# One pass of the relative bias for two batch rows, a written-out attention loop and a first load in halves

### What does this kernel compute?

```python
attn = softmax(einsum('bhqd,bhkd->bhqk', q, k) * scale)      # 16 heads of 8 channels
idx = arange(seq_len)[:, None] - arange(seq_len)[None, :] + (seq_len - 1)
rel_bias = rel_bias_table[idx].transpose(2, 0, 1)[None]      # the table has 511 rows
attn = attn + rel_bias
out = einsum('bhqk,bhkd->bhqd', attn, v)
```

### What was edited?

- The value tile `vpg` has 32 columns a head, of which 9 were used. For groups 0 to 3 GpSimd now also copies the values of the same heads of the second batch row into columns 16 to 23. The one bias product then holds both rows' results; VectorE keeps the second row's in `bias_late`, in a tile that is free at that time, and adds it in groups 4 to 7.
- Groups 4 to 7 have no bias items (`RING_PLAIN`, 34 items), no bias load and no `vary` on GpSimd. The last group's ring holds the output alone.
- The loop over groups 0 to 5 is written out on all five engines.
- The first load comes in halves, one from SyncE's queue and one from ScalarE's. TensorE waits for the first weights by themselves. ScalarE runs one small activation as soon as the constants are there.

```diff
+RING_PLAIN = [item for item in RING if item[0] not in ("bias", "bias_turn")]
+RING_BEFORE_LAST = [item for item in RING_PLAIN if item[1] < 2]
+RING_LAST = [item for item in RING_PLAIN if item[1] < 1]
+RINGS = [RING] * NG + [RING_PLAIN] * (GROUPS - 2 - NG) + [RING_BEFORE_LAST, RING_LAST]
+LATE = 16
...
+        bias_late = oT[:, 1, 0:NG * TH * GW].rearrange("p (n t h d) -> p n t h d", n=NG, t=TH, h=GH)
...
-            sp.dma_start(x0[:, 0], x_tiles(x_in, 0)).then_inc(x_loaded[0], 16)
-            for dst, src in ((w_inT[:], w["w_inT"]), (w_gateT[:], w["w_gateT"]), (w_aT[:], rows_of(w["w_aT"])),
+            sp.dma_start(x0[:, 0, 0:TH], x_tiles(x_in, 0)[:, 0:TH]).then_inc(x_loaded[0], 16)
+            sp.dma_start(w_inT[:], w["w_inT"]).then_inc(w_in_loaded, 16)
+            for dst, src in ((w_gateT[:], w["w_gateT"]), (w_aT[:], rows_of(w["w_aT"])),
...
+                if G + 2 < NG:
                     sp.wait_ge(varying_ready, at(G, varying_ready, 2))
                     load_bias(G + 2)
...
             def v_copy(G, buf):
+                if G < NG:
+                    pool.tensor_copy(vpg[:, buf, :, :, LATE:LATE + HD], v_all[:, bass.ds(G + NG, 1), :, :]...)
                 pool.tensor_copy(vpg[:, buf, :, :, 0:HD], v_all[:, bass.ds(G, 1), :, :]...).then_inc(v_ready, 1)
...
-                pool.wait_ge(bias_loaded, at(G, bias_loaded, 32))
-                pool.tensor_tensor(pause[:], neghalf[:], neghalf[:], ALU.add)
-                vary(G + 1)
+                if G + 1 < NG:
+                    pool.wait_ge(bias_loaded, at(G, bias_loaded, 32))
+                    pool.tensor_tensor(pause[:], neghalf[:], neghalf[:], ALU.add)
+                    vary(G + 1)
...
+            act.dma_start(x0[:, 0, TH:NT], x_tiles(x_in, 0)[:, TH:NT]).then_inc(second_half_loaded, 16)
...
             act.wait_ge(consts, N_CONSTS)
+            act.activation(idle[:], tiny[:], ACT.Identity)
             act.wait_ge(w_small, 16 * 5)
...
                 for h in range(2):
+                    if (n, b, h) == (N_REC, 0, 1):
+                        dve.wait_ge(second_half_loaded, 16)
                     stats_half(n, b, src, h)
...
-                    dve.tensor_tensor(bias_tok[:], slot[:, 0, :].rearrange("p (t g v) -> p t g v", g=GH, v=VW)[:, :, :, 0:HD],
-                                      constant_part(G), ALU.add).then_inc(ring_emptied, 1)
+                    turned = slot[:, 0, :].rearrange("p (t g v) -> p t g v", g=GH, v=VW)
+                    dve.tensor_tensor(bias_late[:, G], turned[:, :, :, LATE:LATE + HD], constant_part(G + NG), ALU.add)
+                    dve.tensor_tensor(bias_tok[:], turned[:, :, :, 0:HD], constant_part(G), ALU.add).then_inc(ring_emptied, 1)
...
-                    dve.tensor_tensor(dst[:, 0:TH], dst[:, 0:TH], bias_tok[:], ALU.add)
+                    dve.tensor_tensor(dst[:, 0:TH], dst[:, 0:TH], bias_tok[:] if G < NG else bias_late[:, G - NG], ALU.add)
...
             def recurrent_in(b):
                 flip_norm(N_REC, b, "Trec")
-                pe.wait_ge(w_rec, 16 * 4)
+                pe.wait_ge(w_in_loaded, 16)
...
-            with pe.Fori(0, (GROUPS - 2) // BUFS) as i:
+            for i in range((GROUPS - 2) // BUFS):
                 for n in range(BUFS):
-                    round_(i * BUFS + n, n, RING)
+                    round_(i * BUFS + n, n, RINGS[i * BUFS + n])
```

More of the change, by code:

```diff
@@ L204 @@
 BIAS_AT = RING.index(("bias", 0, 0))
-RING_BEFORE_LAST = [item for item in RING if item[1] < 2]
-RING_LAST = [item for item in RING if item[1] < 1]
+RING_PLAIN = [item for item in RING if item[0] not in ("bias", "bias_turn")]
+RING_BEFORE_LAST = [item for item in RING_PLAIN if item[1] < 2]
+RING_LAST = [item for item in RING_PLAIN if item[1] < 1]
+RINGS = [RING] * NG + [RING_PLAIN] * (GROUPS - 2 - NG) + [RING_BEFORE_LAST, RING_LAST]
+RING_START = [len(RING_AHEAD) + sum(len(r) for r in RINGS[:G]) for G in range(GROUPS + 1)]
+LATE = 16
 TURN_STEP, LOGITS_STEP, X_STEP = 4, 5, 10
@@ L258, in build @@
         tiny = sb("tiny", [P, 1])
+        idle = sb("idle", [P, 1])
         zero_t = sb("zero_t", [P, NT])
@@ L355, in build @@
         w_small = sem("w_small")
+        w_in_loaded, second_half_loaded = sem("w_in_loaded"), sem("second_half_loaded")
         w_rec, w_mlp, w_ffn, w_att, bo2_ready, k_ones = (sem(n) for n in ("w_rec", "w_mlp", "w_ffn", "w_att", "bo2_ready", "k_ones"))
@@ L373, in build, with ring_at @@
         scores_filled, exp_done, pv_done, pv_out = sem("scores_filled"), sem("exp_done"), sem("pv_done"), sem("pv_out")
-        PER_GROUP = {ring_filled: len(RING), ring_emptied: len(RING), negmax_split: 1, scores_filled: STEPS * GH,
+        PER_GROUP = {negmax_split: 1, scores_filled: STEPS * GH,
                      exp_done: STEPS * GH, pv_done: STEPS, pv_out: 2, varying_ready: 1, v_ready: 1, negmax_loaded: 16 * NPART,
                      bias_loaded: 16}
-        AHEAD = {ring_filled: len(RING_AHEAD), ring_emptied: len(RING_AHEAD)}
-        RING_SHORT = len(RING) - len(RING_BEFORE_LAST)
         def at(G, s, k):
-            short = RING_SHORT if s in (ring_filled, ring_emptied) and isinstance(G, int) and G == GROUPS - 1 else 0
-            return G * PER_GROUP[s] + k + AHEAD.get(s, 0) - short
+            return G * PER_GROUP[s] + k
+        def ring_at(G, k):
+            return RING_START[G] + k
         def ring_slot(k):
             return slot_of(len(RING_AHEAD) + k)
+        out_slot = slot_of(1)
         def emptied(name):
@@ L470, in _ @@
             load_negmax(0, 0)
-            with sp.Fori(0, (GROUPS - 2) // BUFS) as i:
+            for i in range((GROUPS - 2) // BUFS):
                 for n in range(BUFS):
@@ L522, in v_copy @@
             def v_copy(G, buf):
+                if G < NG:
+                    pool.tensor_copy(vpg[:, buf, :, :, LATE:LATE + HD], v_all[:, bass.ds(G + NG, 1), :, :].rearrange("p o t (h d) -> p (o t) h d", d=HD))
                 pool.tensor_copy(vpg[:, buf, :, :, 0:HD], v_all[:, bass.ds(G, 1), :, :].rearrange("p o t (h d) -> p (o t) h d", d=HD)).then_inc(v_ready, 1)
@@ L564, in round_ @@
             def round_(G, n, left):
-                pool.wait_ge(ring_filled, at(G, ring_filled, BIAS_AT + 1))
-                pool.wait_ge(bias_loaded, at(G, bias_loaded, 32))
-                pool.tensor_tensor(pause[:], neghalf[:], neghalf[:], ALU.add)
-                vary(G + 1)
+                pool.wait_ge(ring_filled, ring_at(G, BIAS_AT + 1))
+                if G + 1 < NG:
+                    pool.wait_ge(bias_loaded, at(G, bias_loaded, 32))
+                    pool.tensor_tensor(pause[:], neghalf[:], neghalf[:], ALU.add)
+                    vary(G + 1)
                 if left >= 2:
@@ L572, in round_ @@
                 pool.drain()
-            with pool.Fori(0, (GROUPS - 2) // BUFS) as i:
+            for i in range((GROUPS - 2) // BUFS):
                 for n in range(BUFS):
@@ L740, in step @@
                     if h == GH - 2 and s == NT:
-                        act.wait_ge(ring_filled, at(G, ring_filled, 0))
+                        act.wait_ge(ring_filled, ring_at(G, 0))
                         take_pv(G, 0)
@@ L752, in _ @@
                 step(0, 0, s)
-            with act.Fori(0, (GROUPS - 2) // BUFS) as i:
+            for i in range((GROUPS - 2) // BUFS):
                 for n in range(BUFS):
@@ L1108, in round_items @@
                 for k, item in enumerate(items, first):
-                    dve.wait_ge(ring_filled, at(G, ring_filled, k + 1))
+                    dve.wait_ge(ring_filled, ring_at(G, k + 1))
                     empty(G, g, item, ring_slot(k))
@@ L1131, in attended @@
                 norm(N_FFN1, b, x)
-            with dve.Fori(0, (GROUPS - 2) // BUFS) as i:
+            for i in range((GROUPS - 2) // BUFS):
                 for n in range(BUFS):
-                    round_items(i * BUFS + n, n, RING)
+                    round_items(i * BUFS + n, n, RINGS[i * BUFS + n])
             round_items(GROUPS - 2, GROUPS - 2, RING_BEFORE_LAST[:-1])
@@ L1139, in _ @@
             round_items(GROUPS - 2, GROUPS - 2, RING_BEFORE_LAST[-1:], len(RING_BEFORE_LAST) - 1)
-            round_items(GROUPS - 1, GROUPS - 1, RING_LAST[:2])
             route(1, 0)
-            round_items(GROUPS - 1, GROUPS - 1, RING_LAST[2:], 2)
+            dve.wait_ge(ring_filled, ring_at(GROUPS - 1, 1))
+            empty(GROUPS - 1, GROUPS - 1, RING_LAST[0], out_slot)
             attended_out(1)
@@ L1257, in ffn @@
                         if (f, q) == (1, 1):
-                            pe.wait_ge(ring_emptied, at(GROUPS - 1, ring_emptied, len(RING_LAST)))
+                            pe.wait_ge(ring_emptied, ring_at(GROUPS - 1, len(RING_LAST)))
                             flip_norm(N_FFN1, 1, f"T{f}")
@@ L1303, in recurrent @@
                 xinT = rec[b][0]
+                pe.wait_ge(w_rec, 16 * 3)
                 for c in range(REC):
@@ L1407, in fill_round @@
             def fill_round(G, g, items, k):
```

(19 more changed lines are left out.)

### Where does the old version spend its time?

How to read it: one execution, slowest core, us unless ns; L and a number is a source line. 1 busy time by engine, 2 the same in 40 slices (tenths; PEclk the granted TensorE clock), 3 DMA queues, 4 the chain that set the end, 5 groups by cost and what they waited for, 6 DMA issues and landing times.

```text
span 731.0 us, 11045 instructions
## 1 busy us (share of the span) xinstructions
PE 676.8 (93%) x3458; PEld 279.1 (38%) x3458; DVE 533.7 (73%) x956; ACT 381.1 (52%) x687; POOL 104.7 (14%) x100
## 2 busy tenths in 40 slices
PE   7998899999987999999999899999999999988997
PEld 5453545444663522332332232322323322324443
DVE  5579878638799868868868668778688688308744
ACT  3734223324102257767767467667677577882231
POOL 5920211001046220020020020010200202002000
PEclk9999999999999999999999899999999999999999
DMA  8000000000313112012030120030120000000000
GB/s 258 3 0 0 2 0 1 1 0 6 120 66 114 59 48 76 6 55 67 19 98 12 32 96 1 25 100 1 38 87 3 1 0 2 2 1 0 1 29 29
DMA packets 21416, 26.64 MB, mean 36 GB/s; under 512 B 3312, under 2 KB 12016, under 8 KB 21360
## 3 DMA queue, kind: packets, MB, share of 16 engines
q1 hardware_dynamic: 20496, 25.39, 10.8%
q0 software_dynamic: 144, 0.52, 0.2%
q10 hardware_dynamic: 720, 0.00, 0.1%
HBM read 21.52 MB, written 4.19 MB: 35 GB/s over the span
## 4 chain that ended last, share of the span: by engine, by line
PE 70%; DVE 21%; ACT 3%; issue 2%; DVEq 1%; POOL 1%; DMA 1%; POOLq 0%; ACTq 0%
PE banks L1434 17%; PE banks L1357 15%; PE banks L1420 14%; DVE negmax L1034 7%; PE banks L1160 6%; PE banks L1238 4%; PE banks L1281 3%; PE banks L1371 3%; PE banks L1229 2%; DVE arena L892 2%; PE banks L1173 2%; ACT arena L737 1%; DVE arena L942 1%; DVE arena L894 1%; PE banks L1475 1%
## 5 line engine op out<-in xcount | busy, mean ns | idle before, releaser
L1034 DVE TENSOR_REDUCE negmax<-banks 128x1 f32<-128x1024 f32 x256 | 300.5, 1218 | 67.0 <-PE banks L1357 65.8
L737 ACT ACTIVATE arena<-banks 128x512 f32<-128x512 f32 x512 | 271.7, 601 | 143.9 <-PE banks L1420 140.3
L1357 PE MATMUL banks<-arena 72*128 72x512 bf16 x512 | 154.8, 384 | 15.7 <-DVE negmax L1034 15.2
L1420 PE MATMUL banks<-arena 75*128 75x512 bf16 x512 | 159.3, 382 | 6.3 <-ACT arena L737 3.1
L1434 PE MATMUL banks<-arena 128*32 128x512 f32 x1024 | 137.2, 608 | 0.7 <-ACT arena L737 0.7
L1357 PEld LDWEIGHTS banks<-arena 72*128 72x128 bf16 x512 | 36.4, 97 | 146.8 <-DVE negmax L1034 68.1
L1420 PEld LDWEIGHTS banks<-arena 75*128 75x128 bf16 x512 | 48.3, 98 | 93.6 <-ACT arena L737 47.6
L501 POOL TENSOR_TENSOR rstd<-veps,neghalf 128x4 f32<-128x4 f32 (+1 forms) x24 | 27.1, 1129 | 241.4 <-DVE veps L808 189.6
L1238 PE MATMUL banks<-arena,bT 128*128 128x512 f32 x128 | 60.1, 593 | 1.6 <-ACT arena L591 1.6
L591 ACT ACTIVATE arena<-banks 128x512 f32<-128x512 f32 (+1 forms) x56 | 32.1, 595 | 49.3 <-PE banks L1160 19.3
L892 DVE TENSOR_SCALAR arena<-banks,bi 128x512 f32<-128x512 f32 x32 | 23.9, 746 | 33.0 <-PE banks L1238 33.0
(11 more groups left out here) (132 smaller groups left out, 638.2 us busy)
## 6 DMA issues: line engine op xcount, KB each, us to landing
arena<-qk_scratch SPq DMA_DIRECT2D x192, 48.0 KB
arena<-in_tab SPq DMA_DIRECT2D x8, 1024.0 KB, 6.9
qk_scratch<-arena SPq DMA_DIRECT2D x8, 384.0 KB, 2.7
out<-x SPq DMA_DIRECT2D x4, 256.0 KB, 2.3
x<-in_x SPq DMA_DIRECT2D x1, 512.0 KB, 4.5
x<-in_x POOLq DMA_DIRECT2D x1, 512.0 KB, 7.6
arena<-nm_part SPq DMA_DIRECT2D x24, 8.0 KB, 1.9
w_aT<-in_w_aT SPq DMA_DIRECT2D x1, 256.0 KB, 6.5
```

What stands on the lines that cost most here:

```text
L737: act.activation(probs[s % 2][:, h, :], score_bank(g, n), ACT.Exp, scale=SCALE).then_inc(exp_done, 1)
L1034: return dve.tensor_reduce(negmax[:, buf, k:k + 1], slot.rearrange("p a b -> p (a b)"), axis=AXX, op=ALU.max, negate=True)
L1357: last = pe.matmul(slot[:, half_, :], qs[0:STACK, buf, h, t * P:(t + 1) * P], ks[0:STACK, buf, h, half_ * HALF:(half_ + 1) * HALF], start= ...
L1420: pe.matmul(score_bank(g, n), ks[0:DEPTH, g % BUFS, h, t * P:(t + 1) * P], qs[0:DEPTH, g % BUFS, h, q * HALF:(q + 1) * HALF], start=True, ...
```

### How long did it take before?

| | us |
|---|---|
| median of 3 runs (lowest to highest) | 735.07 (731.84 to 736.51) |
| the profiled execution: its time | 732.73 |
| the profiled execution: its span | 731.0 |
| TensorE matmuls busy | 676.8 (93%) |
| VectorE busy | 533.7 (73%) |
| ScalarE busy | 381.1 (52%) |
| GpSimd busy | 104.7 (14%) |

### Did it help?

The edit saved 2.5% of the run time.

| | before | after |
|---|---|---|
| median of 4 runs each (lowest to highest), us | 733.93 (731.84 to 736.51) | 714.54 (714.39 to 716.37) |
| ratio after / before, 95% interval | | 0.9747 (0.9706 to 0.9787) |
| span of the profiled execution, us | 731.0 | 712.8 |
| time the prediction gave, us | | 716, range 711 to 723 |

What follows compares the result with a forecast made beforehand. The prediction took TensorE to set the pace in the attention loop. It summed 10 + 2.6 - 1 + 5.8 + 1.8 = 19.2 us of gain to 716 us, range 711 to 723.

Steps and rivals of the forecast that it cites:

- The bias: Attention groups 4 to 7: bias product and turning removed, 10 us; fewer crowded ring steps, 2.6 us; added VectorE work, minus 1 us.
- the product and its turn: Groups 4 to 7: the bias product (2.29 us) and turning its result (0.44 us) go, 10.9 us, counted as 10.
- two waits for VectorE: Each group's ring without its two bias items has two crowded steps fewer; six fewer waits at 0.43 us give 2.6 us.
- the last group: Last attention group: exponentials pace some of its steps, so the bias product and turn count 10 us instead of 10.9.
- The second add: Groups 0 to 3: the second bias add and second copy of values cost perhaps 1 us on VectorE.
- The back edge: Attention loop's jump back: writing it out removes TensorE's 2.95 us gap and 2.9 us of slow restart, gaining 5.8 us.
- the half speed behind it: Matmuls after the back edge ran slowly, eight weighing matmuls taking 1.86 us instead of 0.99 us; 2.9 us in all.
- The rival that the prediction priced at 739 us: Straight code fetched anew in every group: four gaps with slow restarts cost 23 us; no separate chance given.
- The start: Kernel start: half a load may land 1 us earlier and the table load moves under a wait; counted 1.8 us.
- the table load: Kernel start: a table load of 1.28 us on the chain moves under a wait, part of the 1.8 us.

### Why was the prediction right?

The prediction gave 716 us, from a sum of 19.2 us; the kernel took 714.54 us beside 733.93 us, 19.4 us less. The main cause is that the bias is weighted for both batch rows at once: with the loop written out and the old start, its part alone took the kernel from 728.67 to 715.32 us, 13.4 us. The written-out loop is the second cause, 6.2 us alone (734.88 to 728.67 us). That the total fits to 0.2 us is in part luck: the bias brought more than forecast, and in the profile the start's gain was lost again behind it.

**The bias (predicted 10 + 2.6 - 1 = 11.6 us, measured 13.4 us by medians, 12.9 us in the traces): right in kind, each term somewhat off.** The prediction held that TensorE sets the pace in the loop and that what leaves its order shortens the kernel. Full groups without bias items took 47.45 us in place of 50.72 us, 3.27 us less. The split was not as predicted. It counted the product and its turn at their length on the chain, 2.73 us a group, and two waits for VectorE at 0.43 us. With the two items left in the ring but made blank, a group took 48.75 us, so their work was worth 1.97 us and the shorter ring 1.3 us. The steps on the chain show why the work is less than its length: the step with the product takes 4.80 us, 1.97 us more than a plain step of 2.83 us, and the step with the turn 2.83 us as well, because each of the two stands in the place of a maximum of 0.43 us. The shorter ring, in turn, gave more than the two waits: two maxima leave crowded steps (2 x 0.43 us), and one wait of 0.45 us a group went, not two (14 waits for VectorE in place of 17). The errors cancel in part: 3.6 us a full group by the prediction's terms, 3.27 us measured. For the last group the prediction took 0.9 us off because exponentials pace steps there. They do: there the step with the product took 4.36 us before, and a step without it takes 2.40 us with an exponential on the chain. But the stretch that holds it still became 3.14 us shorter, nearly the full amount.

**The second add (predicted 1 us lost): the step that failed in this term.** Groups 0 to 3 kept 50.72 us to the hundredth. VectorE was idle for 1.22 us right behind the add. Nine adds in place of one cost 0.27 us a group.

**The back edge (predicted 5.8 us, measured 6.2 us by medians, 5.63 us between the profiles): the gap right, the half speed behind it no fixed price.** Writing the loop out on TensorE alone gave 5.5 us, on the other four engines nothing (ratio 1.001, 0.9983 to 1.0037). So the gap of 2.95 us was TensorE's own. The Trainium skill, in "Runtime: NRT & Kernel Launch", section "Instruction fetch mechanics", says that instructions are prefetched in sequence and that a taken branch to code outside the small window stalls the engine until the target is fetched. By that rule straight code has no such stall, and the traces agree: TensorE's gap is there in both kernels in which its loop stayed (2.95 and 2.55 us) and in no kernel where it was written out, and a gap of 2.77 us on ScalarE stands on the chain where its loop stayed and TensorE's did not. The loads of instructions are in the traces too: around TensorE's gap one queue carried four packets of 16 KB in 25 us where its loop stayed, and one packet where it was written out. That TensorE stood still for one of them is not shown. The rival that the prediction priced at 739 us, code fetched anew in every group with a gap each, did not happen: straight code is loaded all along (26 such packets in the changed kernel), without a gap in the loop.

The half-speed matmuls behind the gap the prediction read from one profile, at 2.9 us; they took 5.94 us there and 3.22 us at full speed, which is 2.7 us less. With TensorE's loop kept and the others written out, the matmuls behind a gap of 2.55 us ran at full speed. The three fastest runs of the kernel before (729.50 to 730.00 us, mean granted clock 0.998) are 1.8 to 2.8 us above the runs at 0.997 with the loop written out on all engines or on TensorE alone (727.18 and 727.67 us). By this estimate at least half of what the medians show is clock, and that 5.8 us fit them is in part luck.

**The start (predicted 1.8 us, measured 0.8 us by medians, within the spread): the mechanism was right, and the size is not settled.** The first half of the load arrived 1.2 us earlier and the table load left the chain. But the first product of the recurrence moved only from 13.13 to 12.06 us in the profile, because ScalarE then waited for the last of five small loads, which landed at 11.21 us. This landing differs between profiles: in two kernels with the same start, other edits in attention and another chip, the recurrence began at 11.44 and 11.27 us, and the first copy of the attention groups was at 278.10 and 278.19 us beside 279.60 us before, 1.4 to 1.5 us earlier. These two profiles have no slow stretch on the way.

The changed kernel's profile reached that copy 0.65 us later than the kernel before. Its 1.07 us were still whole where the sum of values began (233.99 beside 235.06 us), although a stretch at 60 to 70 us had been slow: a wait for VectorE behind it took that up. They were lost there, because the sum of values took 3.42 us instead of 1.95 us at a granted clock of 0.53, that is mostly at 1.2 GHz in place of 2.4 GHz. What TensorE did before was the same in both: two waits of 0.53 and 1.12 us for VectorE. The Trainium skill, in "TensorE: Matmul & The Clock Gate", Part 1, section "What's actually happening", says of the slow matmuls at the start of a kernel that their number differs between runs of the same kernel. The runs here agree in kind: the mean granted clock of the 27 runs of the kernel before lies between 0.986 and 0.998. No run here counts the slow matmuls at the start. Where the slow stretches lie differs between the profiles: with the old start the stretch at 65 to 70 us was slow and 234 us was not, and with all loops but TensorE's written out 70 to 85 us and the sum of values at 238 us were slow.

What stays open: which of these slow stretches belong to a kernel and which to a run. One profile of each kernel cannot tell, and what the start brings at the end of the kernel is below the spread of the medians.

### What carries over to other kernels?

Where one engine's order is nearly unbroken, count what leaves it by how much longer its step is than a plain one, and then look at how the remaining items fall into the steps: here the even spread of the maxima was 1.3 of the 3.27 us. A loop back edge on the engine that sets the pace is worth reading from the trace: a gap with no cause around the branch, once for each jump back, is a price that writing the loop out returns. Gains of a microsecond ahead of a long chain with waits are easily lost in the pacing engine's clock, so they should be judged by the event that they move, in more than one profile, and not by the total alone.

### What did the runs show of the hardware that was not expected?

- A back edge cost 2.95 and 2.55 us on TensorE in two kernels and 2.77 us on ScalarE in one; on ScalarE only 0.65 us of it reached the group's length. Around TensorE's gap four packets of instructions of 16 KB came in 25 us, and one in straight code.
- TensorE's clock fell to half behind waits of 0.53 and 1.12 us in some profiles and not in others with the same waits: the sum of values took 1.95 us in the kernel before and in five of the experiments, 3.42 us in the changed kernel and 3.41 us with all loops but TensorE's written out.
- A small load of 0.5 KB took 7.91 us to land in the changed kernel, longer than the 256 KB of the half row issued in front of it (3.8 us). It is slow by itself: it took 6.9 to 7.4 us in the kernels with the old start, where no large load stood in front of it in ScalarE's queue, and 7.1 to 7.9 us in those with the new one.
